# Mixture-of-experts rows: added onto the output by accumulating indirect transfers in place of a combine stage

## The chip, the cores and the metric

One core of one Trainium2 chip. The time is that of the device, in microseconds (us), as the median of three executions; one more execution was profiled. PE is TensorE, DVE VectorE, ACT ScalarE, POOL GpSimd, SP SyncE.

## What is computed

`x` is 8 x 512 rows (batch x channel) of 1024 values, in float32. A gated attention-like layer (long convolutions over the 1024 positions) is added to x; then a mixture of experts, gated likewise:

```python
scores = softmax(x @ G)                       # 4096 rows, 8 experts
value, indices = top_k(scores, 2)
w = one_hot(indices) weighted by value
gated = silu(x @ gate_w[e]) * (x @ up_w[e])   # 1024 -> 128, per expert
out = sum_e w[e] * (gated @ down_w[e])        # 128 -> 1024
lr = x @ lora_A[e]                            # 1024 -> 16
out = out + sum_e w[e] * (lr @ lora_B[e])     # 16 -> 1024
x = x + tanh(g_ffn) * out                     # x inside the products is layer-normed
```

So each of the 4096 rows gets two expert rows and two low-rank rows.

## The kernel before, in words

The rows are 32 tiles (NT) of 128 rows by 1024 (L). Precise products are three products in the type float32r, of a high part and a low part (the rest after rounding) of each operand: high x high, low x high, high x low. Each engine has its own program; semaphores order them. There are four stages, each a block of its own that all engines leave together.

*Attention* (`attend`, lines 85 to 743). A loop over 32 tiles. PE does the convolutions (lines 628 to 630), transposes, and for each tile a projection (`project`, line 699) of the normed rows on 136 columns (AC): the low-rank matrices of all experts (128) and the 8 router columns. The high and low columns lie side by side, so a pair of products has 272 and 136 columns; `take_small` (line 440, ACT) and `take_lr` (line 554, DVE) put the result into the tile `lr`. SP stores the new x (`x1`, line 238) and the normed rows (`normed`, line 244) in DRAM. Beside that a thirty-second of the expert weights per tile (768 columns) is loaded, split by ACT (line 419) and POOL (line 313), and stored as `whi` and `wlo`.

*Routing* (`route_tokens`, line 817). DVE computes softmax, the two best experts and their weights `wt` in a chain in which each operation waits for the one before (`link`); PE counts the rows of each expert (lines 1008 to 1019); DVE gives every chosen row a place. Places are cut into 72 slots (SLOTS) of 128 rows, each slot of a single expert, an expert's last one padded. Products of indicator tiles (lines 948 to 1037) give for each slot the list of its rows, `token`. POOL multiplies the low-rank values by `wt` (line 987); PE transposes them in four groups (line 1025), ACT and DVE take their high and low parts. SP loads the weights of the first two experts. POOL issues the first two gathers of rows (line 812).

*Slots* (`experts_on_slots`, line 1043). For each of 72 slots: POOL gathers 128 normed rows of 4 KB by an indirect transfer into one of two buffers; PE transposes them (line 1192), ACT and DVE take high and low parts (lines 1117, 1153), PE multiplies by the gate and up weights (lines 1204 to 1206: 8 chunks x 3 products of 256 columns), ACT applies silu (line 1125), DVE multiplies (line 1166), PE transposes (line 1227), ACT and DVE take parts (1129, 1170), PE multiplies by the down weights (lines 1218 to 1220: 2 x 3 products of 512 columns) into D, ACT and DVE each copy a half to `made` (lines 1135, 1160; two buffers), and POOL stores it in DRAM (line 1095). On PE the order within slot k is: transposes of slot k+1, first product of k, second product of k-1, transpose of k's h. POOL's order is gather k+3, store k-1. The second product waits until D of the slot before is copied out, and a copy out until the store of two slots before has landed. SP waits until an expert's slots are done, then loads the weights of the next but one (line 774), two loads at a time, and after them tiles of x1 for the last stage (`Base.load`, line 798).

*Combine* (`combine`, line 1264). For each tile POOL picks by two indirect transfers the two made rows of each of the 128 rows (line 1299), PE multiplies the 128 weighted low-rank values by the low-rank B matrices (lines 1326 to 1328), DVE adds that to the tile of x1 (line 1310) and then both picks times their weights (line 1314), and SP stores the tile (line 1289).

Of the kernel before, what the change touches and what calls it, by code (L numbers as in the profile page):

```python
# [68 lines left out]
class Constants:  # L69


    def __init__(self, nc, ctx, g_xattn, g_ffn, ident, order, utri, ones, iota, grid, number):
# [5 lines left out]
        self.grid = sb("grid", [P, SLOTS])  # L78
        self.number = sb("number", [P, NT])
# [5 lines left out]
def attend(nc, lr, constants, x_d, c_d, k_d, dskip_d, ag_d, w_d, khi_d, klo_d, kshi_d, kslo_d, x1_d, normed_d, whi_d, wlo_d):  # L85
# [3 lines left out]
    with ctx:  # L89
# [29 lines left out]
        ag = sb("ag", [P, NC, AC])  # L119
        p_small = sb("p_small", [P, AC])  # L120
        ag_parts = sb("ag_parts", [P, NC, 2, AC], F32R)
        w_raw, w_hi, w_lo = sb("w_raw", [P, WQ]), sb("w_hi", [P, WQ], F32R), sb("w_lo", [P, WQ], F32R)
# [69 lines left out]
        with nc.Block() as block:  # L192

            @block.sync
            def _(eng):
# [31 lines left out]
                def body(i, p, first=False, last=False):  # L227
# [9 lines left out]
                    if not first:  # L237
                        eng.dma_start(x1_d[i - 1], x_new[1 - p][:]).then_inc(x_out[1 - p], 16)
# [23 lines left out]
                eng.dma_start(x1_d[NT - 1], x_new[1][:]).then_inc(x_out[1], 16)  # L262
# [78 lines left out]
            def _(eng):  # L341
# [98 lines left out]
                def take_small(i):  # L440
                    eng.wait_ge(ag_ready, i + 1)
                    if not (isinstance(i, int) and i < 1):
                        eng.wait_ge(lr_done, i)
                    nc.scalar.copy(p_small[:], XP[:, AC:2 * AC]).then_inc(small_done, 1)

# [47 lines left out]
            def _(eng):  # L493
# [60 lines left out]
                def take_lr(i):  # L554
                    eng.wait_ge(ag_ready, i + 1)
                    at = slice(i, i + 1) if isinstance(i, int) else bass.ds(i, 1)
                    to = lr[:, at, :].rearrange("p o n -> p (o n)")
                    eng.wait_ge(small_done, i + 1)
                    nc.vector.tensor_tensor(to, XP[:, 0:AC], p_small[:], ALU.add).then_inc(lr_done, 1)

# [63 lines left out]
            def _(eng):  # L624
# [121 lines left out]
class Chosen:  # L746


    def __init__(self, nc, ctx):
        sb = lambda n, s, dt=F32: ctx.enter_context(nc.sbuf_tensor(n, s, dt))  # L750
        self.lt_hi = sb("lt_hi", [P, TOKENS], F32R)
        self.lt_lo = sb("lt_lo", [P, TOKENS], F32R)
        self.row = sb("row", [P, 2, NT], mybir.dt.uint32)
        self.w = sb("wsel", [P, 2, NT])
        self.token = sb("token", [P, SLOTS], mybir.dt.uint32)
        self.table = sb("table", [P, 2, SLOTS], mybir.dt.int32)
# [3 lines left out]
class Weights:  # L760


    def __init__(self, nc, ctx):
        sb = lambda n, s, dt=F32: ctx.enter_context(nc.sbuf_tensor(n, s, dt))
        self.hi = sb("wt_hi", [P, 2, WC], F32R)
        self.lo = sb("wt_lo", [P, 2, WC], F32R)
        self.landed = ctx.enter_context(nc.semaphore("weights_landed"))

    def load(self, eng, whi_d, wlo_d, e, singly=False):

        for q in range(NT // E):
            cols = slice(q * WQ, (q + 1) * WQ)
            for part, d in ((self.hi, whi_d), (self.lo, wlo_d)):
                eng.dma_start(part[:, e % 2, cols].bitcast(F32), d[NT // E * e + q]).then_inc(self.landed, 16)
            if singly:
                eng.wait_ge(self.landed, LANDED * e + 32 * (q + 1))


class Base:


    def __init__(self, nc, ctx, lr, weights, rows):
        sb = lambda n, s, dt=F32: ctx.enter_context(nc.sbuf_tensor(n, s, dt))
        sem = lambda n: ctx.enter_context(nc.semaphore(n))
        own = NB - NT * AC // L - 2 * (WC // L)
        self.tiles = sb("base", [P, own, L])

        self.at = [self.tiles[:, t, :] for t in range(own)]
        self.at += [view(lr[:], [[1, L]], t * L) for t in range(NT * AC // L)]
        self.at += [part[:, (E - 2) % 2, t * L:(t + 1) * L].bitcast(F32) for part in (weights.hi, weights.lo) for t in range(WC // L)]  # L790

        self.at += [part[:, (E - 1) % 2, t * L:(t + 1) * L].bitcast(F32) for part in (weights.hi, weights.lo) for t in range(WC // L)]
        self.at += [b[:] for b in rows.buffer]
        self.late = [sem(f"late_in{i}") for i in range(NT - NB)]
        self.lb, self.lb_hi, self.lb_lo = sb("lb", [P, L]), sb("lb_hi", [P, L], F32R), sb("lb_lo", [P, L], F32R)
        self.landed, self.lb_in, self.lb_high = sem("base_landed"), sem("lb_in"), sem("lb_high")

    def load(self, eng, x1_d, tiles):
        for t in tiles:
            eng.dma_start(self.at[t], x1_d[t]).then_inc(self.landed, 16)  # L800
            eng.wait_ge(self.landed, 16 * t + 16)
# [15 lines left out]
def route_tokens(nc, keep, weights, rows, lr, constants, normed_d, whi_d, wlo_d):  # L817

    ctx = ExitStack()
    with ctx:  # L820
# [19 lines left out]
        is_slot = sb("is_slot", [P, 2, NT, SLOTS])  # L840
        groups = sb("groups", [P, NT // GT, E], F32R)
        slot_number = sb("slot_number", [P, 2, NT, SLOTS], F32R)
        ended = sb("ended", [P, SLOTS, E])
        expert = sb("expert", [P, SLOTS])
        CNT, IDX = ps("CNT", [P, HALF]), ps("IDX", [P, HALF])
        TOT = CNT[:, NT * E:(NT + 1) * E]
        LT = [ps(f"LT{p}", [P, L]) for p in range(3)]
        LG = NT * P // L
# [8 lines left out]
        lw_done = sem("lw_done")  # L857
        lt_done = sem("lt_done")
        lthi_done, ltlo_done = sem("lthi_done"), sem("ltlo_done")
        at = {}  # L860

        with nc.Block() as block:

            @block.sync
            def _(eng):
                for e in range(2):
                    weights.load(eng, whi_d, wlo_d, e)
                eng.wait_ge(weights.landed, 2 * LANDED)

            @block.vector  # L870
            def _(eng):
# [16 lines left out]
                def low(g):  # L888
                    eng.wait_ge(lthi_done, g + 1)
                    V.tensor_tensor(keep.lt_lo[:, L * g:L * (g + 1)], LT[g % 3][:], keep.lt_hi[:, L * g:L * (g + 1)].bitcast(F32),  # L890
                                    ALU.subtract).then_inc(ltlo_done, 1)

# [6 lines left out]
                lg = lr[:, :, ER:AC]  # L899
# [40 lines left out]
                V.tensor_copy(keep.row[:], place[:])  # L940
# [6 lines left out]
                for c in range(2):  # L947
                    step(V.tensor_tensor(is_slot[:, c], slot_f[:, c, :].rearrange("p (t o) -> p t o", o=1).to_broadcast([P, NT, SLOTS]),
                                         grid[:].rearrange("p (o s) -> p o s", o=1).to_broadcast([P, NT, SLOTS]), ALU.is_equal),
                         "slot%d" % c)  # L950
                    for half in range(2):
# [5 lines left out]
                low(0)  # L957

                link(V.tensor_tensor(ended[:], grid[:].rearrange("p (s o) -> p s o", o=1).to_broadcast([P, SLOTS, E]),
                                     end.rearrange("p (o e) -> p o e", o=1).to_broadcast([P, SLOTS, E]), ALU.is_ge))  # L960
# [433 lines left out]
```

## Time and profile before

| what | us |
|---|---|
| median of three executions (1623.1 to 1625.71) | 1625.39 |
| the profiled execution, its own time | 1624.56 |
| its span, first to last instruction | 1622.7 |
| PE busy in it (90%) | 1457.9 |
| DVE busy (77%) | 1251.0 |
| POOL busy (66%) | 1072.0 |
| ACT busy (47%) | 760.1 |

The mean granted clock of PE is 0.947 of full. The page divides the span in 40 slices of 40.6 us and gives tenths of busy time in each; the views by stretch give the same in chosen stretches. In timelines, matmuls overlap: the length of one is its time from start to result, and the distance between the starts of two is what each costs. A line of several instructions (x8) is merged.

### The profile page before, as it was taken

The numbers are of one execution on the slowest core, as the hardware profiler recorded it, in microseconds if no ns is written. First come the engines' busy times: TensorE is split into PE (matmuls) and PEld (weight loads), VectorE is DVE, ScalarE is ACT, GpSimd is POOL, SyncE is SP. The second block draws the span as 40 slices with busy tenths as digits, with TensorE's granted clock in tenths as the row PEclk, the third lists the DMA queues.
The fourth block names the chain that finished last, engine by engine and source line by source line (L and its number), as shares of the span: only waits on it lengthen the run. The fifth ranks groups of instructions, "written<-read, shape, count | busy, mean of one in ns | idle before, by whom it ended". The sixth has DMA issues, their size and how long they took to land. (4 is left out here: it accounts for less than half of the span.)

```text
span 1622.7 us, 32674 instructions
## 1 busy us (share of the span) xinstructions
PE 1457.9 (90%) x10532; PEld 1393.6 (86%) x10533; DVE 1251.0 (77%) x1799; ACT 760.1 (47%) x1297; POOL 1072.0 (66%) x761
## 2 busy tenths in 40 slices
PE   3999999999999999999999997369999999995553
PEld 3999999999999999999999997369999989894331
DVE  3999999999999999999999996854444444444798
ACT  5555655655656656656656652123333333330000
POOL 6989889889889889889889881332322323224454
PEclk9999999999999999999999998569999999997577
DMA  6766766766766766766766761426888888867998
GB/s 199 212 200 212 224 198 211 225 202 206 228 191 215 230 200 204 226 198 209 233 198 202 231 197 75 156 79 219 300 301 311 302 292 299 278 232 259 404 379 343
DMA packets 119598, 376.40 MB, mean 232 GB/s; under 512 B 14032, under 2 KB 14544, under 8 KB 119568
## 3 DMA queue, kind: packets, MB, share of 16 engines
q1 hardware_dynamic: 89616, 266.96, 51.7%
q0 software_dynamic: 29952, 109.07, 19.1%
q8 instruction: 16, 0.26, 0.1%
q14 instruction: 14, 0.11, 0.0%
HBM read 261.74 MB, written 114.23 MB: 232 GB/s over the span
## 5 line engine op out<-in xcount | busy, mean ns | idle before, releaser
L527 DVE TENSOR_REDUCE oT<-z 128x128 f32<-128x1280 f32 x256 | 380.4, 1486 | 7.8
L628 PE MATMUL Y<-kvhi,t_hi 128*128 128x288 f32 x1280 | 381.7, 298 | 0.0
L629 PE MATMUL Y<-kvlo,t_hi 128*128 128x288 f32 x1280 | 378.0, 295 | 0.0
L630 PE MATMUL Y<-kvhi,t_lo 128*128 128x288 f32 x1280 | 377.3, 295 | 0.0
L302 POOL TENSOR_TENSOR kvlo<-kv,kvhi 128x1152 fp32r<-128x1152 f32 x128 | 340.7, 2684 | 0.0
L285 POOL TENSOR_TENSOR kv<-cT 128x768 f32<-128x768 f32 x128 | 238.2, 1861 | 9.0 <-DMA cT<-in_c 9.0
L629 PEld LDWEIGHTS Y<-kvlo,t_hi 128*128 128x128 f32 x1280 | 241.2, 188 | 0.0
L630 PEld LDWEIGHTS Y<-kvhi,t_lo 128*128 128x128 f32 x1280 | 241.1, 188 | 0.0
L628 PEld LDWEIGHTS Y<-kvhi,t_hi 128*128 128x128 f32 x1280 | 240.8, 188 | 0.0
L510 DVE TENSOR_TENSOR z<-Y,qT 128x512 f32<-128x512 f32 x256 | 177.1, 692 | 50.5 <-PE Y L630 41.8
L1095 POOL DMA_DIRECT2D made_rows<-made x72 | 41.0, 569 | 252.8 <-DVE made L1160 246.7
L1204 PE MATMUL GU<-wt_hi,xu_hi 128*128 x576 | 169.1, 294 | 0.0
L1205 PE MATMUL GU<-wt_hi,xu_lo 128*128 x576 | 163.1, 283 | 0.0
L1206 PE MATMUL GU<-wt_lo,xu_hi 128*128 x576 | 163.0, 283 | 0.0
L628 PE MATMUL Y<-kvhi,u_hi 128*128 128x288 f32 x512 | 155.3, 303 | 0.0
L296 POOL TENSOR_TENSOR diff<-kv 128x576 f32<-128x576 f32 x64 | 91.9, 1435 | 91.6 <-ACT kv L346 91.5
L630 PE MATMUL Y<-kvhi,u_lo 128*128 128x288 f32 x512 | 151.1, 295 | 0.0
L629 PE MATMUL Y<-kvlo,u_hi 128*128 128x288 f32 x512 | 150.8, 295 | 0.0
L1153 DVE TENSOR_TENSOR xu_lo<-XU,xu_hi 128x1024 fp32r<-128x1024 f32 x72 | 88.2, 1225 | 77.5 <-ACT xu_hi L1117 76.1
L357 ACT CAST kvhi<-kv 128x1152 fp32r<-128x1152 f32 x128 | 140.7, 1149 | 0.0
L513 DVE TENSOR_TENSOR z<-Y,qT 128x384 f32<-128x384 f32 x256 | 140.3, 548 | 0.0
L506 DVE TENSOR_TENSOR Y<-Y,common 128x576 f32<-128x576 f32 x128 | 97.6, 763 | 31.0 <-PE Y L630 31.0
(173 smaller groups left out, 3537.0 us busy)
## 6 DMA issues: line engine op xcount, KB each, us to landing
made_rows<-made POOLq DMA_DIRECT2D x72, 512.0 KB
cT<-in_c SPq DMA_DIRECT2D x32, 768.0 KB, 8.1
t_hi<-khi SPq DMA_DIRECT2D x64, 384.0 KB, 3.7
t_lo<-klo SPq DMA_DIRECT2D x64, 384.0 KB, 5.1
u_hi<-kshi SPq DMA_DIRECT2D x64, 320.0 KB, 5.9
u_lo<-kslo SPq DMA_DIRECT2D x64, 320.0 KB, 6.8
x_nat<-in_x SPq DMA_DIRECT2D x32, 512.0 KB, 4.1
x<-x_new SPq DMA_DIRECT2D x32, 512.0 KB, 4.9
```

The costliest lines, as they stand in the source:

```text
L285: nc.gpsimd.tensor_tensor(view(o, [[YC, NC // 2], [IB, ND - 1], [1, IB]], IB), view(cc, [[WR, NC // 2], [0, ND - 1], [1, IB]]), view(cc, [ ...
L302: nc.gpsimd.tensor_tensor(kvlo[h][:, c0:c0 + NC // 2, :], kv[:, c0:c0 + NC // 2, :], kvhi[h][:, c0:c0 + NC // 2, :].bitcast(F32), ALU.subt ...
L357: nc.scalar.copy(kvhi[h][:, c0:c0 + NC // 2, :], kv[:, c0:c0 + NC // 2, :]).then_inc(kvhi_done, 1)
L510: nc.vector.tensor_tensor(view(zz, [[ZC, 2], [2 * SK, ND], [2, IB]]), view(y, [[HALF, 2], [IB, ND], [1, IB]]), view(q, [[WR, 2], [0, ND], ...
L513: nc.vector.tensor_tensor(view(zz, [[ZC, 2], [2 * IB, ND - 1], [2, IB]], 1), view(y, [[HALF, 2], [IB, ND - 1], [1, IB]], IB), view(q, [[WR ...
L527: nc.vector.tensor_reduce(oT[p][:, 2 * r:2 * r + 2, h * IB:(h + 1) * IB], view(z[s][:], [[ZC, 2], [2, IB], [2 * IB, ZS], [1, 2]]), AX.XY, ...
L628: nc.tensor.matmul(out, w_hi[:, w], m_hi[:, c, :], start=start, stop=False)
L629: nc.tensor.matmul(out, w_hi[:, w], m_lo[:, c, :], start=False, stop=False)
L630: return nc.tensor.matmul(out, w_lo[:, w], m_hi[:, c, :], start=False, stop=stop)
L1204: nc.tensor.matmul(out, xt_hi[p][:, c, :], wh, start=c == 0, stop=False)
L1205: nc.tensor.matmul(out, xt_lo[p][:, c, :], wh, start=False, stop=False)
L1206: mm = nc.tensor.matmul(out, xt_hi[p][:, c, :], wl, start=False, stop=c == NC - 1)
```

## The change

- The projection in attention keeps only the 8 router columns (pairs of 16 and 8). The new x is stored at once in the output tensor, which has one tile more, a spare one.
- The low-rank A matrix of each expert joins its gate and up weights (272 columns, KF), its B matrix comes as three blocks (high, high, low) on partitions 0, 32 and 64 of `lora_b`. The weight pieces per tile are 832 columns instead of 768.
- In a slot the 16 low-rank values are copied three times beside h, transposed by a second transpose, split on DVE, and multiplied by `lora_b` in one product of 512 columns per half, added in D.
- The routing weights `wt` go to DRAM; POOL gathers for each slot its 128 weights (`row_weights`), and the copies out multiply by them.
- POOL adds the made rows onto the rows of the output by an indirect transfer with `compute_op=ALU.add` (`scatter`), each waiting for the whole of the one before. Padding rows go to the spare tile.
- The combine, `Base`, and the parts of routing that weighted and transposed the low-rank values go. There are 71 slots.

```diff
@@ -50,15 +50,17 @@
 HALF = 512
 E, F, R = 8, 128, 16
-ER = E * R
-AC = ER + E
-WC = NC * 2 * F + L
+ST = 32
+KF = 2 * F + R
+WC = NC * KF + L
 WQ = E * WC // NT
+BQ = R * L // P * E // NT
+WT = WQ + BQ
 TOKENS = NT * P
 GT = 4
-NB = 24
-LANDED = 32 * NT // E
-SLOTS = 2 * TOKENS // P + E
+LANDED = 32 * NT // E + 48
...
-                        nc.tensor.matmul(XP[:, 0:2 * AC], n2_hi[:, c, :], ag_parts[:, c].rearrange("p o n -> p (o n)"),
+                        nc.tensor.matmul(XP[:, 0:2 * E], n2_hi[:, c, :], ag_parts[:, c].rearrange("p o n -> p (o n)"),
                                          start=c == 0, stop=False)
-                        mm = nc.tensor.matmul(XP[:, 0:AC], n2_lo[:, c, :], ag_parts[:, c, 0, :], start=False, stop=c == NC - 1)
+                        mm = nc.tensor.matmul(XP[:, 0:E], n2_lo[:, c, :], ag_parts[:, c, 0, :], start=False, stop=c == NC - 1)
                     mm.then_inc(ag_ready, 1)
...
     def load(self, eng, whi_d, wlo_d, e, singly=False):
+        for n, d in enumerate((whi_d, whi_d, wlo_d)):
+            to = self.lb[n * ST:n * ST + R, e % 2, :].bitcast(F32).rearrange("r (m q n) -> r m q n", m=P // R, n=BQ)
+            part = bass.AP(tensor=d.tensor, offset=d.offset + NT // E * e * P * WT + WQ,
+                           ap=[[P // R * WT, R], [WT, P // R], [P * WT, NT // E], [1, BQ]])
+            eng.dma_start(to, part).then_inc(self.landed, 16)
+        if singly:
+            eng.wait_ge(self.landed, LANDED * e + 48)
         for q in range(NT // E):
             cols = slice(q * WQ, (q + 1) * WQ)
             for part, d in ((self.hi, whi_d), (self.lo, wlo_d)):
-                eng.dma_start(part[:, e % 2, cols].bitcast(F32), d[NT // E * e + q]).then_inc(self.landed, 16)
+                eng.dma_start(part[:, e % 2, cols].bitcast(F32), d[NT // E * e + q, :, 0:WQ]).then_inc(self.landed, 16)
...
+                V.memset(weights.lb[:].bitcast(F32), 0.0).then_inc(weights.lb_zero, 1)
...
-                for c in range(2):
-                    V.tensor_scalar(keep.w[:, c, :], top[c][:], gt[:, 0:1], None, ALU.mult)
...
+                V.tensor_scalar(keep.token[:], IDX[:, 0:SG], -1.0, 0.0, ALU.add, ALU.max).then_inc(token_done, 1)
+                link(V.tensor_scalar(found[:], IDX[:, 0:SG], -1.0, 0.0, ALU.add, ALU.max))
+                V.scalar_tensor_tensor(out=keep.weight_at[:], in0=found[:], scalar=float(E), in1=expert[:], op0=ALU.mult, op1=ALU.add)
+                V.scalar_tensor_tensor(out=keep.dest[:], in0=IDX[:, 0:SG], scalar=-1.0, in1=spare[:], op0=ALU.add, op1=ALU.add)
...
+                eng.wait_ge(weights.lb_zero, 1)
+                for e in range(2):
+                    weights.load(eng, whi_d, wlo_d, e)
+                eng.dma_start(spare_d, normed_d[0:P, :]).then_inc(spare_out, 16)
+                eng.wait_ge(rt, at["weights"])
+                eng.dma_start(weight_d, wt[:]).then_inc(weight_out, 16)
+                eng.wait_ge(weights.landed, 2 * LANDED)
+                eng.wait_ge(spare_out, 16)
+                eng.wait_ge(weight_out, 16)
...
-                eng.wait_ge(rt, at["weights"])
-                lora = lr[:, :, 0:ER].rearrange("p t (e r) -> p t e r", e=E)
-                nc.gpsimd.tensor_tensor(lora, lora, wt[:].rearrange("p t (e o) -> p t e o", o=1).to_broadcast([P, NT, E, R]),
-                                        ALU.mult).then_inc(lw_done, 1)
...
-                eng.dma_start(base.lb[:], lb_d).then_inc(base.lb_in, 16)
                     weights.load(eng, whi_d, wlo_d, x, singly=True)
-                    base.load(eng, x1_d, range((x - 2) * early // (E - 2), (x - 1) * early // (E - 2)))
...
+                def row_weights(k):
+                    p = k % 2
+                    if k > 1:
+                        eng.wait_ge(d_out[0], k - 1)
+                        eng.wait_ge(d_out[1], k - 1)
+                    eng.indirect_dma_start(out=wrow[p][:], out_offset=None, in_=weight_d,
+                                           in_offset=bass.IndirectOffsetOnAxis(ap=keep.weight_at[:, k:k + 1], axis=0)) \
+                        .then_inc(w_in[p], 16)
+
+                def scatter(k):
                     eng.wait_ge(d_out[0], k + 1)
                     eng.wait_ge(d_out[1], k + 1)
-                    eng.dma_start(made_d[k], made[k % 2][:]).then_inc(made_out[k % 2], 16)
-
-
+                    if k:
+                        eng.wait_ge(scattered, 16 * k)
+                    eng.indirect_dma_start(out=rows_d,
+                                           out_offset=bass.IndirectOffsetOnAxis(ap=keep.dest[:, k:k + 1], axis=0),
+                                           in_=made[k % 2][:], in_offset=None, compute_op=ALU.add).then_inc(scattered, 16)
...
                         eng.wait_ge(xt_ready, k + 2)
                         rows.gather(eng, keep, normed_d, k + 3)
                     if k:
-                        store(k - 1)
-                store(SLOTS - 1)
+                        scatter(k - 1)
+                        if k + 1 < SLOTS:
+                            row_weights(k + 1)
+                scatter(SLOTS - 1)
+                eng.wait_ge(scattered, 16 * SLOTS)
...
-                    nc.scalar.activation(h[p][:], GU[p][:, 0:F], ACT.Silu).then_inc(silu_done, 1)
+                    nc.scalar.copy(view(h[p][:], [[ST, 3], [1, R]], F),
+                                   view(GU[p][:], [[0, 3], [1, R]], 2 * F)).then_inc(lr_done, 1)
+                    nc.scalar.activation(h[p][:, 0:F], GU[p][:, 0:F], ACT.Silu).then_inc(silu_done, 1)
...
-                    nc.scalar.copy(ht_hi[p][:], HT[:, 0:P]).then_inc(hhi_done, 1)
+                    nc.scalar.copy(ht_hi[p][:], HT[:, 0:2 * P]).then_inc(hhi_done, 1)
+                    eng.wait_ge(w_in[p], 8 * (k - p) + 16)
                     if not (isinstance(k, int) and k < 2):
-                        eng.wait_ge(made_out[p], 8 * (k - p))
-                    nc.scalar.copy(made[p][:, 0:HALF], D[0][:]).then_inc(d_out[0], 1)
+                        eng.wait_ge(scattered, 16 * (k - 1))
+                    nc.scalar.mul(made[p][:, 0:HALF], D[0][:], wrow[p][:, 0:1]).then_inc(d_out[0], 1)
...
-                    nc.vector.tensor_copy(made[p][:, HALF:L], D[1][:]).then_inc(d_out[1], 1)
+                        eng.wait_ge(scattered, 16 * (k - 1))
+                    nc.vector.tensor_scalar(made[p][:, HALF:L], D[1][:], wrow[p][:, 0:1], None, ALU.mult).then_inc(d_out[1], 1)
...
-                    nc.vector.tensor_tensor(ht_lo[p][:], HT[:, 0:P], ht_hi[p][:].bitcast(F32),
-                                            ALU.subtract).then_inc(hlo_done, 1)
-
+                    nc.vector.tensor_tensor(ht_lo[p][:], HT[:, 0:P], ht_hi[p][:, 0:P].bitcast(F32), ALU.subtract)
+                    nc.vector.tensor_tensor(ht_hi[p][ST:2 * ST, P:2 * P], HT[ST:2 * ST, P:2 * P],
+                                            ht_hi[p][ST:2 * ST, P:2 * P].bitcast(F32), ALU.subtract).then_inc(hlo_done, 1)
...
-                    out = GU[p][:, 0:2 * F]
+                        eng.wait_ge(lr_done, k - 1)
+                    out = GU[p][:, 0:KF]
...
-                        nc.tensor.matmul(D[c][:], ht_hi[p][:], wh, start=True, stop=False)
+                        lb = weights.lb[:, bass.ds(odd, 1), part].rearrange("p o n -> p (o n)")
+                        nc.tensor.matmul(D[c][:], ht_hi[p][:, 0:P], wh, start=True, stop=False)
                         nc.tensor.matmul(D[c][:], ht_lo[p][:], wh, start=False, stop=False)
-                        mm = nc.tensor.matmul(D[c][:], ht_hi[p][:], wl, start=False, stop=True)
+                        nc.tensor.matmul(D[c][:], ht_hi[p][:, 0:P], wl, start=False, stop=False)
+                        mm = nc.tensor.matmul(D[c][:], ht_hi[p][:, P:2 * P], lb, start=False, stop=True)
                     mm.then_inc(d_ready, 1)
...
+                    eng.wait_ge(lr_done, k + 1)
-                    nc.tensor.transpose(HT[:, 0:P], h[p][:], ident[:]).then_inc(ht_ready, 1)
+                    nc.tensor.transpose(HT[:, 0:P], h[p][:, 0:F], ident[:])
+                    nc.tensor.transpose(HT[:, P:2 * P], h[p][:, F:2 * F], ident[:]).then_inc(ht_ready, 1)
```

## Rows read from the trace of the kernel before

**Rows 1.** Busy time by stretch: start:end, length, engines, clock, DMA share, GB/s:

```profile
500.00:600.00 100.00, 99.45 (x767) 98.78 (x766) 91.53 (x137) 60.63 (x99) 89.80 (x56) 1.00 0.72 219
1003.00:1077.00 74.00, 32.49 (x150) 30.59 (x148) 51.26 (x68) 10.87 (x18) 25.64 (x7) 0.55 0.31 114
1077.00:1469.20 392.20, 383.65 (x2808) 356.25 (x2808) 181.15 (x289) 149.56 (x290) 108.29 (x141) 0.99 0.79 270
1469.20:1622.70 153.50, 75.65 (x192) 48.18 (x192) 118.62 (x96) 0.00 (x0) 73.88 (x65) 0.69 0.94 359
```

**Rows 2.** The chain of waits that ended last, by line:

```profile
by line: DMA pick<-made_rows,row 5.4%; DVE base L1314 1.0%; POOL pick L1299 0.7%; issue 0.5%; DVE wt_lo L1314 0.3%; DVE wt_hi L1314 0.3%; DVE lr L1314 0.3%; DVE slot_rows L1314 0.2%; POOLq L1280 0.1%; DVE base L1310 0.1%; DVE lr L1310 0.1%;
```

**Rows 3.** Timeline of PE in attention, a projection: start, length (us), instruction:

```profile
493.30 0.33 PE L704 MATMUL XP<-ag_parts,n_hi 128*128 128x272 f32 x1
...
494.72 0.34 PE L704 MATMUL XP<-ag_parts,n_hi 128*128 128x272 f32 x1
```

**Rows 4.** Timeline of weight loads in routing, half clock:

```profile
1049.39 3.49 PEld L1037 LDWEIGHTS IDX<-slot_number,is_row 128*128 128x128 f32 x16 [8.48 <-POOL slot_number L994]
```

**Rows 5.** Timeline of routing, DVE, POOL and PE:

```profile
1029.50 7.40 DVE L925 TENSOR_SCALAR wsel<-top,gt 128x32 f32<-128x32 f32 x2
...
1029.54 7.17 POOL L987 TENSOR_TENSOR lr<-lr,wt 128x4096 f32<-128x4096 f32 x1 [49.93 <-DVE wt L922]
...
1031.42 0.35 PE L1019 MATMUL CNT<-sums,ones_r 128*128 128x8 f32 x1
...
1036.84 0.07 DVE L927 MEMSET cum<- 128x9 f32 x1
```

**Rows 6.** Line 572, a clearing on DVE: min/median/max in ns:

```profile
L572 DVE MEMSET z<- x1: 1125/1125/1125, 8.6 to 8.6; 128x1280 f32 x1
```

**Rows 7.** Timeline of two expert slots:

```profile
1250.49 0.40 PE L1219 MATMUL DD<-wt_hi,ht_lo 128*128 x1
...
1251.19 0.39 PE L1219 MATMUL DD<-wt_hi,ht_lo 128*128 x1
...
1251.95 0.69 DVE L1160 COPY made<-DD 128x512 f32<-128x512 f32 x1 [0.88 <-PE DD L1220]
...
1253.19 0.57 POOL L1095 DMA_DIRECT2D made_rows<-made  x1 [3.41 <-DVE made L1160]
...
1254.08 0.28 PE L1204 MATMUL GU<-wt_hi,xu_hi 128*128 x1
...
1255.16 0.28 PE L1204 MATMUL GU<-wt_hi,xu_hi 128*128 x1
...
1257.03 1.04 PE L1192 MATMUL XU<-const_ident,slot_rows 128*128 128x128 f32 x8
...
1258.45 0.57 POOL L1095 DMA_DIRECT2D made_rows<-made  x1 [3.43 <-DVE made L1160]
```

**Rows 8.** Lines 812 and 1299, the gathers of rows and the picks, landing times last:

```profile
L812 POOL DMA_INDIRECT slot_rows<-normed,token x72: 936/964/1425, 1068.9 to 1447.1; - x72
...
DMA to landing us min/median/max: 6.0/7.1/11.6
```

**Rows 9.** Last store of a slot: its issue, POOL after it, the DMA's stretch:

```profile
1469.20 0.53 POOL L1095 DMA_DIRECT2D made_rows<-made  x1 [2.39 <-DVE made L1160]
...
L1074 POOLq COMPARE_BRANCH  x1: 43/43/43, 1472.1 to 1472.1; - x1
...
L1074 POOLq DRAIN  x1: 2682/2682/2682, 1472.3 to 1472.3; - x1
...
1470.20:1471.60 1.40, 0.00 (x0) 0.00 (x0) 0.00 (x0) 0.00 (x0) 0.00 (x0) 0.50 0.91 375
```

**Rows 10.** A store landing alone (line 264), and SP's waits in the slots:

```profile
DMA to landing us min/median/max: 2.6/2.6/2.6
...
SPq L774 <- DMA wt_lo<-wlo: 106.8, 18, 8.1
...
SPq L800 <- DMA base<-x: 49.4, 10, 5.7
```

More of the change, by code:

```diff
@@ L750, in __init__ @@
         sb = lambda n, s, dt=F32: ctx.enter_context(nc.sbuf_tensor(n, s, dt))
[L751 to L756, printed above, removed]
+        U32 = mybir.dt.uint32
+        self.token, self.dest = sb("token", [P, SG], U32), sb("dest", [P, SG], U32)
+        self.weight_at = sb("weight_at", [P, SG], U32)
+        self.table = sb("table", [P, 2, SG], mybir.dt.int32)
         self.ends = sb("ends", [P, E], mybir.dt.int32)
@@ L773, in load @@
             for part, d in ((self.hi, whi_d), (self.lo, wlo_d)):
-                eng.dma_start(part[:, e % 2, cols].bitcast(F32), d[NT // E * e + q]).then_inc(self.landed, 16)
+                eng.dma_start(part[:, e % 2, cols].bitcast(F32), d[NT // E * e + q, :, 0:WQ]).then_inc(self.landed, 16)
             if singly:
[L776 to L801, printed above, removed]
+                eng.wait_ge(self.landed, LANDED * e + 48 + 32 * (q + 1))
 class Rows:
@@ L814, in gather, with route_tokens @@
             .then_inc(self.landed[k % 2], 16)
-def route_tokens(nc, keep, weights, rows, lr, constants, normed_d, whi_d, wlo_d):
+def route_tokens(nc, keep, weights, rows, logits, constants, normed_d, whi_d, wlo_d, weight_d, spare_d):
     ctx = ExitStack()
@@ L839, in route_tokens @@
         is_row = sb("is_row", [P, 2, NT, P], F32R)
-        is_slot = sb("is_slot", [P, 2, NT, SLOTS])
+        is_slot = sb("is_slot", [P, 2, NT, SG])
         groups = sb("groups", [P, NT // GT, E], F32R)
-        slot_number = sb("slot_number", [P, 2, NT, SLOTS], F32R)
-        ended = sb("ended", [P, SLOTS, E])
-        expert = sb("expert", [P, SLOTS])
+        slot_number = sb("slot_number", [P, 2, NT, SG], F32R)
+        ended = sb("ended", [P, SG, E])
+        expert, found, spare = sb("expert", [P, SG]), sb("found", [P, SG]), sb("spare", [P, SG])
         CNT, IDX = ps("CNT", [P, HALF]), ps("IDX", [P, HALF])
         TOT = CNT[:, NT * E:(NT + 1) * E]
-        LT = [ps(f"LT{p}", [P, L]) for p in range(3)]
-        LG = NT * P // L
         misc = sem("misc")
@@ L856, in route_tokens @@
         idx_done = sem("idx_done")
-        lw_done = sem("lw_done")
-        lt_done = sem("lt_done")
-        lthi_done, ltlo_done = sem("lthi_done"), sem("ltlo_done")
+        weight_out, spare_out = sem("weight_out"), sem("spare_out")
         at = {}
         with nc.Block() as block:
[L864 to L868, printed above, removed]
             @block.vector
@@ L886, in step @@
                     ins.then_inc(rt, 1)
[L888 to L891, printed above, removed]
                 def tokens(c):
@@ L956, in _ @@
                                              ALU.is_equal), "row%d%d" % (c, half))
-                low(0)
-                link(V.tensor_tensor(ended[:], grid[:].rearrange("p (s o) -> p s o", o=1).to_broadcast([P, SLOTS, E]),
-                                     end.rearrange("p (o e) -> p o e", o=1).to_broadcast([P, SLOTS, E]), ALU.is_ge))
+                link(V.tensor_tensor(ended[:], grid[:].rearrange("p (s o) -> p s o", o=1).to_broadcast([P, SG, E]),
+                                     end.rearrange("p (o e) -> p o e", o=1).to_broadcast([P, SG, E]), ALU.is_ge))
@@ L961, in _ @@
                 link(V.tensor_reduce(expert[:], ended[:], AX.X, ALU.add))
-                link(V.tensor_scalar(keep.table[:, 0, :], expert[:], float(E - 1), None, ALU.min))
+                link(V.tensor_scalar(expert[:], expert[:], float(E - 1), None, ALU.min))
+                link(V.tensor_copy(keep.table[:, 0, :], expert[:]))
                 link(V.tensor_scalar(keep.table[:, 1, :], keep.table[:, 0, :], 1, None, ALU.bitwise_and))
                 V.tensor_copy(keep.ends[:], end)
-                low(1)
@@ L1068, in experts_on_slots @@
         d_out = [sem(f"d_out{c}") for c in range(2)]
-        made_out = [sem(f"made_out{p}") for p in range(2)]
+        w_in = [sem(f"wrow_in{p}") for p in range(2)]
+        scattered = sem("scattered")
         def table(kind, k):
@@ L1332, in build @@
-def build(nc, x, c, k, dskip, g1, g2, ident, ag, w, lb, order, utri, ones, iota, grid, number, out):
+                slot(SLOTS - 1, 0, last=True)
+                finish(SLOTS - 1, 0)
+def build(nc, x, c, k, dskip, g1, g2, ident, ag, w, order, utri, ones, iota, grid, number, out):
     dram = lambda n, s: nc.dram_tensor(n, s, F32).ap()
```

209 lines of the change are left out of this document (68 added, 141 removed).

## The prediction

> **What bounds the kernel now.** The page gives PE as the busiest engine over the span, which says little of stages with different limits, so the busy time by stretch comes first [rows 1]. Attention runs to 1003 us with PE busy 99.45 of 100 us at a granted clock of 1.00 (the level of 2.4 GHz). Routing (1003 to 1077) is a chain of small DVE operations, PE mostly idle and its clock near 0.5 (1.2 GHz). The expert slots (1077 to 1469.2) have PE busy 383.65 of 392.20 us, DMA at 0.79. The combine (1469.2 to 1622.7, 153.5 us) has PE idle half the time and DMA at 0.94; the chain that ended last consists of its picks [rows 2]. So PE sets attention and slots, and DMA the combine, which the change drops.
>
> **Attention: nothing.** The projection behind each tile has eight pairs of products; their columns go from 272 and 136 to 16 and 8. I read what limits a pair. At full clock six pairs take 494.72 - 493.30 = 1.42 us, 0.237 per pair, 0.119 per product [rows 3]. At half clock 16 weight loads beside 72-column products take 3.49 us, 0.218 each [rows 4]; twice the clock makes that 0.109. A pair already costs about two weight loads, so fewer columns save 0 to 0.02 x 16 x 32 = 10 us; I take 0, since the rows differ by little. Each tile's expert weights grow from 768 to 832 columns: POOL's and ACT's work on them grows by 8%, some 0.2 us a tile, under PE's 99.45; uncovered it would be 5 us.
>
> The Trainium skill (TensorE: Matmul & The Clock Gate, Back-to-back issue gap) gives about 81 ns for a product and its weight load at 128 columns. By it the projection would save (0.119 - 0.081) x 16 x 32 = 19 us; the half-clock row speaks against so low a floor; the last rival holds this case.
>
> **Routing: -3.2 us.** POOL's multiplication of the low-rank values by the weights (7.17 us) goes, and with it the two DVE scalings that ran beside it, of which one waited for it; DVE's next link starts at 1036.84 though the counts it needs were there at 1031.42 + 0.35 [rows 5]. That is 5.0 us after a hop of 0.1. New ahead of everything on DVE is the zeroing of 2048 columns; at 1.125 us for 1280 [rows 6] it costs 1.8, and the first weight loads on SP wait for it too. -5.0 + 1.8 = -3.2. The later group transposes and subtractions ran under POOL. SP gets six small loads, a 512 KB copy and the store of token weights in 4096 runs of 32 bytes, for which no row has a price; it has from 1030 to the block's end at 1072 as cover. If it needs more, routing ends late by the excess.
>
> **Slots, PE's side: +49.4 us.** Two slots are 1258.45 - 1253.19 = 5.26 us apart; a 256-column product takes 1.08/9 = 0.120, a 512-column one 0.70/3 = 0.233, a transpose at most 1.04/8 = 0.13 [rows 7]. Added per slot: 24 products with 16 more columns, at (0.233 - 0.120)/256 per column 0.007 each, 0.17 us (none if the weight load covers them, twice that at most); two 512-column products, 0.47; one transpose, 0.13. The new period is 6.03 us; 71 x 6.03 - 72 x 5.26 = 428.1 - 378.7 = +49.4 (bounds +37 to +61). ACT's extra 48-column copy ahead of the silu lies under the second product, which precedes the transpose that needs it and grows by 0.47.
>
> **Slots, the scatter chain.** This is the doubtful term. Each accumulating scatter waits for the whole one before it, so issue to landing plus the hop back must fit in 6.03 us. POOL also issues a gather of row weights per slot: three issues of 0.96 [rows 8] are 2.9 us, which fits. Next gathers of rows queue behind them but are needed two slots later.
> The lower end is the last plain store: issued at 1469.20, POOL past its wait at 1472.1, so 2.9 us [rows 9]; the transfer itself is 0.91 of 1.4 us, 1.27 us, of that. The upper end is a read and then a write: 7.1 for a pick in the loaded combine [rows 8] and 2.9, 10.0 us. I take the store's row, nearest in direction and size, and add what differs: each row of the output is read as well as the made row, 1.3 more, and an indirect issue is 0.96 where the plain one is 0.57, 0.4 more. Landing 4.6 us; with the hop of 0.55 from DVE's end (1252.64) to POOL's issue [rows 7] 5.15 us. On an unloaded DMA this fits under 6.03.
> It is not always unloaded. A 512 KB store by SP lands in 2.6 us when alone, and for a load of that size in the slots SP waits 49.4/10 = 4.9 [rows 10], 2.3 more. The weights of six experts come in 24 rounds of 106.8/18 = 5.9 us [rows 10]; 4% more bytes and a small extra round each make about 164 us. In these the scatter takes 5.15 + 2.3 = 7.45, 1.4 over PE's period, for 164/7.45 = 22 slots: +31 us. D has one buffer and made two, so late scatters stop the copies out and then PE at its second product. The base loads (24 tiles) go; they kept DMA at 0.79, and without them the scatters' second read has room.
>
> The Trainium skill (Collectives: The Full Stack, The bandwidth ceiling) says that an adding DMA is slower only since it reads two sources, 32.35 against 62.28 GB/s. By it the 1.27 us become 2.44 and the forecast stands; no row here shows an adding DMA.
>
> **Combine: -153.5 + 7.7 us.** All after the last store's issue goes. In its place stand the last scatter's landing, 4.6, POOL's drain, 2.7 [rows 9], and 0.4 for hops.
>
> **Sum.** 1622.7 - 3.2 + 49.4 - 153.5 + 7.7 = 1523.1 with the scatters hidden; + 31 = 1554.1 us of span. The profiled execution took 1624.56, 1.9 over its span, and the median is 0.8 above that: 1557.
>
> **Rivals.**
> *Scatters hidden throughout* (0.30): they land in under 6 us even beside weight loads. For it: the removed base traffic. Against: 4.9 for a simple load. Result 1523 + 2.7 = 1526, between 1512 and 1538 by the bounds of PE's terms.
> *The scatter chain is the bound* (0.28), slower than before. Mechanism: an engine reads the old row and writes the sum one after the other, or adds slowly, so that every slot lasts as long as a scatter. It decides from an average period of 6.03 + (1622.7 - 1523.1)/71 = 7.43 us. With 8.2 the time is 1523 + 154 + 3 = 1680; with a pick's least time and a store, 6.0 + 2.9 + 0.55 = 9.45, it is 1769. For it: the rows lie scattered in the output, and a pick from scattered rows never lands in under 6.0 [rows 8]. Against: the store's 2.9, and that picks land in a full DMA.
> *Narrow projections do pay* (0.04): a product costs its columns alone. A pair of 24 columns would fall from 0.237 to near 0.02, up to 55 us over 32 tiles, and the forecast to about 1500. The half-clock weight loads speak against it.
>
> **Numbers.** Forecast 1557 with 0.38 (its own range 1538 to 1610), the hidden chain 0.30, the bound chain 0.28, the narrow projection 0.04. Of the bound chain about half lies under 1715, so 1512 to 1715 leaves out some 0.18. A measurement of this kernel tells about 0.2% from no change. Faster: 0.38 + 0.30 + 0.04 less 0.01 that the forecast's tail takes to the other side, 0.71; within 0.2%: 0.02, the strip about 7.43 us; slower 0.27.
>
> **What would show it.** Right: attention still ends near 1003 and the slots begin near 1074; the slot period is 6.0 us where SP loads nothing and 7 to 7.5 where it does, PE's idle time then standing before the second product, released by the copies out; scatters land in 4 to 5 us when alone; the end comes 8 us after the last scatter's issue. Wrong: a period above 6.1 in every slot with POOL always waiting for the scatter before (the bound chain), or a flat 6.0 throughout (hidden), or project products closer than 0.10 us.

## The result and the profile after

The changed kernel takes 1620.34 us (median of 20 runs, 1616.91 to 1624.91), the kernel before 1623.85 beside it (20 runs): ratio 0.9978, 95% interval 0.997 to 0.9986. The forecast was 1557. A whole stage of 153.5 us is gone and 3.5 us are gained, so the question is what took the rest. The profiled execution took 1619.27 us for a span of 1617.5.

Busy time by stretch in the changed kernel, with stretches cut as in [rows 1] (start:end, length, PE, PEld, DVE, ACT, POOL, granted clock, DMA share, GB/s): attention, routing, slots, and all behind the last scatter's issue.

```profile
500.00:600.00 100.00, 99.45 (x768) 98.69 (x766) 92.34 (x139) 60.23 (x100) 88.73 (x58) 1.00 0.69 214
997.00:1065.00 68.00, 24.69 (x110) 23.49 (x109) 41.84 (x69) 6.70 (x14) 18.94 (x7) 0.50 0.49 143
1065.00:1605.04 540.04, 449.80 (x2982) 409.73 (x2982) 201.83 (x355) 167.52 (x356) 247.03 (x210) 0.96 0.76 174
1605.04:1617.50 12.46, 0.00 (x0) 0.00 (x0) 0.00 (x0) 0.00 (x0) 1.57 (x1) 0.50 0.27 42
```

The slots now last 540.0 us where they lasted 392.2, and PE, busy 98% of them in [rows 1], is busy 83%. No other engine is near full, and DMA fell from 0.79 to 0.76. When nothing is busy, things wait for each other in turn. The chain that ended last, by engine and by line, as the page has it, names the scatter where [rows 2] had the picks:

```profile
DMA 28%; issue 4%; PE 1%; POOLq 0%; ACT 0%; DVE 0%; POOL 0%
DMA out<-made,dest 28%; POOLq L1061 0%; PE XU L1166 0%; PE GU L1179 0%; PE GU L1180 0%; PE GU L1181 0%; POOL out L1062 0%; ACT L1098 0%; DVE xu_lo L1125 0%; POOLq L1051 0%; ACT xu_hi L1088 0%; DVE made L1133 0%; PE DD L1198 0%; PE DD L1195 0%; PE DD L1197 0%
```

The waits of 1075 to 1600 us: total, times, longest.

```profile
POOL out L1062 <- DMA out<-made,dest: 218.2, 66, 6.8
...
PE XU L1166 <- DMA slot_rows<-normed,token: 71.8, 50, 4.8
```

The scatter itself: time of an issue on POOL in ns, and time from issue to landing.

```profile
L1062 POOL DMA_INDIRECT out<-made,dest x71: 1566/1606/1617, 1084.8 to 1605.0; - x71
...
DMA to landing us min/median/max: 5.8/6.4/10.1
```

66 of these scatters waited for the one before and for nothing later; the row of gathers that PE waits for (made 50 times) is told of below. The chain of waits in a quiet stretch (SP's loads are over) shows one turn of the ring, start and length in us:

```profile
1534.15 6.22 DMA out<-made,dest
1540.38 0.02 issue
1540.40 0.04 POOLq L1061
1540.44 0.54 issue
1540.98 0.02 POOLq L1051
1541.00 0.19 issue
1541.19 6.25 DMA out<-made,dest
```

6.22 from issue to landing and 0.8 back to the next issue: 7.04 us. From 1084.8 to 1605.04 there are 70 periods, 7.43 us on average, and this is the point at which the prediction's rival of a bound chain decides (7.43). PE's own period, where a slot happens not to wait, is in its timeline, first transposes of two slots:

```profile
1290.14 1.04 PE L1166 MATMUL XU<-const_ident,slot_rows 128*128 128x128 f32 x8
...
1296.08 1.04 PE L1166 MATMUL XU<-const_ident,slot_rows 128*128 128x128 f32 x8
```

5.94 us. So PE needs 5.94 us for a slot and then waits for the ring, that is, for the wait, the issue and the landing of one scatter after the other. Behind the last scatter (issue 1605.04) POOL gets past its wait 6.0 us later, and then its drain lasts 6.06 us, where [rows 9] had 2.68:

```profile
L1036 POOLq COMPARE_BRANCH  x1: 46/46/46, 1611.0 to 1611.0; - x1
L1036 POOLq DRAIN  x1: 6057/6057/6057, 1611.2 to 1611.2; - x1
```

### The profile page after: what moved, and what is told of

Its sections match the earlier page's. It is cut to its first block and busy times, and to the rows that moved or that the text cites. A ratio compares the mean times of both kernels' runs of the same rounds, so it can differ in the third digit from the quotient of the medians.

```text
span 1617.5 us, 32903 instructions
## 1 busy us (share of the span) xinstructions
PE 1438.4 (89%) x10482; PEld 1389.6 (86%) x10483; DVE 1141.3 (71%) x1770; ACT 774.1 (48%) x1359; POOL 1135.7 (70%) x765
## 5 line engine op out<-in xcount | busy, mean ns | idle before, releaser
L1062 POOL DMA_INDIRECT out<-made,dest x71 | 113.9, 1604 | 241.6 <-DMA out<-made,dest 223.3
L512 DVE TENSOR_TENSOR z<-Y,qT 128x512 f32<-128x512 f32 x256 | 176.8, 691 | 50.4 <-PE Y L632 41.5
L1179 PE MATMUL GU<-wt_hi,xu_hi 128*128 x568 | 174.8, 308 | 0.0
L1181 PE MATMUL GU<-wt_lo,xu_hi 128*128 x568 | 168.1, 296 | 0.0
L1180 PE MATMUL GU<-wt_hi,xu_lo 128*128 x568 | 167.7, 295 | 0.0
L1166 PE MATMUL XU<-const_ident,slot_rows 128*128 128x128 f32 x568 | 83.1, 292 | 82.9 <-DMA slot_rows<-normed,token 71.8
L1166 PEld LDWEIGHTS XU<-const_ident,slot_rows 128*128 128x128 f32 x568 | 67.0, 148 | 95.8 <-DMA slot_rows<-normed,token 50.0
```

The costliest lines, as they stand in the source:

```text
L512: nc.vector.tensor_tensor(view(zz, [[ZC, 2], [2 * SK, ND], [2, IB]]), view(y, [[HALF, 2], [IB, ND], [1, IB]]), view(q, [[WR, 2], [0, ND], ...
L1166: mm = nc.tensor.transpose(XT[:, c * P:(c + 1) * P], xr[p][:, c * P:(c + 1) * P], ident[:])
L1179: nc.tensor.matmul(out, xt_hi[p][:, c, :], wh, start=c == 0, stop=False)
L1180: nc.tensor.matmul(out, xt_lo[p][:, c, :], wh, start=False, stop=False)
L1181: mm = nc.tensor.matmul(out, xt_hi[p][:, c, :], wl, start=False, stop=c == NC - 1)
```

## The experiments

Theory: the ring of serial scatters is the bound, and loads lengthen it only in part. Rivals: the DMA engines' throughput, the weight loads, the 128 scattered rows themselves.

**No serial wait, two targets** (e4_two_targets). The same transfers, odd slots onto another tensor; a scatter waits for the one two before.

```diff
-   if k:
-       eng.wait_ge(scattered, 16 * k)
-   eng.indirect_dma_start(out=rows_d,
+   if k > 1:
+       eng.wait_ge(scattered[k % 2], 8 * (k - k % 2))
+   eng.indirect_dma_start(out=(rows_d, other_d)[k % 2],
...
```

> Edit: odd slots add onto another tensor, so a scatter never waits for the one before it, only for the one two before (left out: the odd slots' part of the output). Same transfers, same bytes. Theory (serial chain): 1512 to 1545 us, within 8 us of the kernel that waits at a change of expert alone. Rival (DMA throughput): above 1600 us. If adding onto the same tensor in quick succession is itself slow, this one is faster than that kernel by more than 15 us.

Measured: 1520.96 us, ratio 0.9366 (0.9336 to 0.9397). The slots by stretch:

```profile
1065.70:1508.34 442.64, 430.42 (x2982) 397.99 (x2982) 201.85 (x355) 167.68 (x356) 247.03 (x211) 0.99 0.89 211
1508.34:1520.90 12.56, 0.00 (x0) 0.00 (x0) 0.00 (x0) 0.00 (x0) 1.56 (x1) 0.55 0.38 64
```

442.6 us with PE busy 97% of them: PE is the bound again, and the predicted length of hidden slots, 392.2 + 49.4 = 441.6, is met. The DMA engines carry 211 GB/s here and 174 in the changed kernel, so throughput was not the limit. The wait costs 1620 - 1521 = 99 us. The other half of the expectation, within 8 us of the kernel that waits at a change of expert alone, missed: that kernel, shown below, is 42 us slower. That is the sign the expectation set for a slow addition onto the same tensor; what the 42 us are is taken up there.

**No weight loads for experts 2 to 7** (e3_no_loads).

```diff
-   for x in range(2, E):
-       eng.wait_ge(d_ready, eng.value_load(keep.ends[0:1, x - 2:x - 1], min_val=1, max_val=SLOTS))
-       weights.load(eng, whi_d, wlo_d, x, singly=True)
+   eng.wait_ge(d_ready, 1)
...
-   eng.wait_ge(weights.landed, LANDED * e + LANDED)
+   eng.wait_ge(weights.landed, 2 * LANDED)
```

> Edit: the weights of experts 2 to 7 are not loaded (left out: slots of these experts compute with the first two experts' weights). Theory (the chain, of which loads slow only a part): the period falls from 7.43 us to the 7.1 of an unloaded chain, 71 x 0.33 = 23 us less: 1590 to 1600 us. Rival (contention with weight loads is what makes the scatters late): the period falls to PE's 5.94 and the time to 1512 to 1530 us.

Measured: 1597.06 us, ratio 0.9833 (0.9816 to 0.9849), inside the theory's range. Scatters and landings:

```profile
L1059 POOL DMA_INDIRECT out<-made,dest x71: 1566/1606/1617, 1084.8 to 1582.8; - x71
...
DMA to landing us min/median/max: 5.8/6.2/7.6
```

(1582.8 - 1084.8)/70 = 7.11 us with no load beside it. The loads are worth 0.32 us a slot, 22 us; the prediction gave them 31, all that it added for late scatters. The rest of the 99, some 77 us, is a ring that is too long even alone.

**A write in place of the addition** (e2_plain_write), the serial wait kept.

```diff
-   in_=made[k % 2][:], in_offset=None, compute_op=ALU.add)
+   in_=made[k % 2][:], in_offset=None)
```

> Edit: the indirect transfer writes and does not add (left out: the sums of the output), its serial wait is kept. If the adding (a read before the write) makes the landing of 6.3 us, issue to landing falls to 4 to 4.5 us and the period to 6.0: 1515 to 1545 us. Rival (the indirect form and the 128 scattered rows cost it): issue to landing stays at 5.8 us or more and the time within 1 per cent of 1620.

Measured: 1521.82 us, ratio 0.9362 (0.9344 to 0.938). POOL's scatters, issues in ns:

```profile
L1062 POOL DMA_INDIRECT out<-made,dest x71: 979/982/993, 1088.2 to 1508.5; - x71
```

The last links of the chain (start, length):

```profile
1504.34 3.33 DMA out<-made,dest
...
1507.74 0.76 issue
1508.49 0.98 POOL out L1062
```

The time is inside the expected range, the landing below its 4 to 4.5. It is 3.33 us from the issue, alone: the sum of the plain store's 2.9 and 0.4 for an indirect issue with which the prediction began. Writing to scattered rows costs nothing beyond that sum. The addition is what costs: 0.98 us of issue become 1.61, and 3.33 of landing become 5.84, in the last wait of the changed kernel, alone as well (the same wait took 5.99 and 5.83 in two other kernels here):

```profile
1598.38 5.84 DMA out<-made,dest
```

**Half of each row** (e7_half_columns). Same 128 rows, 512 columns each.

```diff
-   eng.indirect_dma_start(out=rows_d,
+   eng.indirect_dma_start(out=rows_d.rearrange("r (a l) -> (r a) l", a=2),
...
-                          in_=made[k % 2][:], in_offset=None, compute_op=ALU.add)
+                          in_=made[k % 2][:, 0:HALF], in_offset=None, compute_op=ALU.add)
```

> Edit: a scatter adds only the first 512 columns of each row, at rows of half the length (left out: the rest of the output); same number of rows, serial wait kept. If what adding costs goes by bytes: issue to landing 4.3 to 4.8 us, the period PE's, 1518 to 1535 us. If it goes by rows (128 descriptors, each a read and then a write): 5.8 us or more, 1590 us or more.

Measured: 1517.73 us, ratio 0.9344 (0.9323 to 0.9364), 0.3 us under the range for a cost by bytes. The scatters' issues in ns:

```profile
L1062 POOL DMA_INDIRECT out<-made,dest x71: 1567/1607/1620, 1087.0 to 1504.7; - x71
```

The last two landings of its chain. The first had only the gather of a slot's weights issued behind it, the second nothing:

```profile
1494.02 4.58 DMA out<-made,dest
...
1499.41 4.50 DMA out<-made,dest
```

The issue costs the same 1.6 us, so it doesn't go by bytes (the number of rows was not varied); the landing, alone, falls from 5.84 to 4.50. If the rest is linear in bytes, which two sizes can't show, a whole row set takes 2 x 1.34 = 2.7 us of transfer and 3.2 are fixed, half of these POOL's issue. The plain store's transfer was at most 1.4 us [rows 9], and 1.27 by the prediction. The Trainium skill (Collectives: The Full Stack, The bandwidth ceiling) puts the adding phase of a ring collective at about half the rate of the copying one, since an addition reads two sources. No collective runs here, but by the linear split 2.7 against 1.3 is near that ratio. What the ratio leaves out are the issue's 0.6 us, and about half a microsecond that stays unplaced.

**The operand of the projection wide again** (e6_wide_project): 272 and 136 columns, zeros in the added ones.

```diff
+WIDE = 136
...
-   ag_parts = sb("ag_parts", [P, NC, 2, E], F32R)
+   ag_parts = sb("ag_parts", [P, NC, 2, WIDE], F32R)
...
-   nc.tensor.matmul(XP[:, 0:2 * E], n2_hi[:, c, :], ag_parts[:, c].rearrange("p o n -> p (o n)"),
+   nc.tensor.matmul(XP[:, 0:2 * WIDE], n2_hi[:, c, :], ag_parts[:, c].rearrange("p o n -> p (o n)"),
...
```

> Edit: the narrow projection's operand is padded with zeros to 136 columns, so that a pair of products is again 272 and 136 columns wide; nothing else. Theory (columns made the attention 7.6 us shorter): it ends at 1004.5 again and the whole is 7 to 8 us longer, 1627 to 1629 us. Rival (another part of the change made it shorter, such as the small copies behind the projection): the time stays within 2 us of 1620.

Measured: 1620.1 us (1615.02 to 1624.5, 6 runs), ratio 0.9967 (0.9947 to 0.9986). By the time, 7 to 8 us more are ruled out: they would put the ratio at 1.002, above the interval. An effect of 3 us can't be seen, since the changed kernel's own runs spread over 8 us. The traces are sharper. DVE's read of the accumulator behind each tile's residual, ns, and starts of the first and last of 32. The kernel before:

```profile
L541 DVE DVE_READ_ACCUMULATOR x_new<-OP,gt,x_nat x32: 81/84/85, 65.1 to 1004.5; 128x1 f32 x32
```

The changed kernel:

```profile
L543 DVE DVE_READ_ACCUMULATOR x_new<-OP,gt,x_nat x32: 80/82/85, 60.6 to 997.0; 128x1 f32 x32
```

The changed kernel with the wide operand:

```profile
L546 DVE DVE_READ_ACCUMULATOR x_new<-OP,gt,x_nat x32: 80/82/85, 62.4 to 1001.7; 128x1 f32 x32
```

31 tiles take 939.4, 936.4 and 939.3 us. The columns are worth 3.0 us and no more; both theories were half right. (The nine other kernels with the narrow projection took 936.3 or 936.4 here.) The other 4.5 us of the 7.5 lie ahead of the first tile, of which up to 2.2 may be chance, since those nine had their first read between 61.0 and 62.8. The wide kernel still loads the narrow matrix, and its first read, 62.4, is among them. Before its first tile ScalarE waits for the projection's matrix, which was 17 times as wide. Its timeline before:

```profile
12.03 0.20 ACT L451 ACTIVATE gt<-const_g_xattn 128x1 f32<-128x1 f32 x1 [5.32 <-DMA ag<-in_ag]
```

And in the changed kernel, 2.95 us earlier:

```profile
9.08 0.20 ACT L453 ACTIVATE gt<-const_g_xattn 128x1 f32<-128x1 f32 x1 [2.01 <-DMA ag<-in_ag]
```

**Wait only where rows can meet** (e1_same_expert). Slots of one expert hold different tokens, so their scatters can't meet; the serial wait is needed at a change of expert and among the empty slots, which all use the spare rows. DVE computes, behind the routing, the number that each slot's copy has to wait for.

```diff
     def scatter(k):
-        if k:
-            eng.wait_ge(scattered, 16 * k)
...
     def copy_out(k, p):
         eng.wait_ge(d_ready, k + 1)
         eng.wait_ge(w_in[p], 8 * (k - p) + 16)
...
-            eng.wait_ge(scattered, 16 * (k - 1))
...
+                eng.wait_ge(scattered[p], 8 * (k - p))
+            eng.wait_ge(scattered[1 - p], eng.value_load(table(2, k), min_val=1, max_val=16 * SLOTS))
```

> Edit: a scatter waits for the one before it only where the expert changes (and among the empty slots at the end), since rows of one expert never meet; everything else waits for the scatter two before. Theory (the serial chain of scatters is the bound): the period falls from 7.43 us to PE's own 5.94, 71 x 1.49 = 106 us less, some of it kept where weight loads slow the gathers: 1512 to 1545 us. Rival (the DMA engines cannot carry the slots' traffic any faster): two scatters in flight each take 8 to 14 us instead of 6.3, the period stays above 7.2, the time above 1600.

Measured: 1563.16 us, ratio 0.9635 (0.9601 to 0.967). The direction holds, the size missed: 18 us above the range. The read of the number from memory to a register on VectorE's queue, which stands ahead of each copy, is the suspect (ns, min/median/max); the next two kernels move it:

```profile
L1146 DVEq TENSOR_LOAD <-table x70: 301/1146/1625, 1093.9 to 1543.2; - x70
```

**The read on POOL** (e5_wait_on_pool), **or a stage ahead on ScalarE** (e8_wait_on_act), whose edit against the kernel above is, in ScalarE's part (the kernel that reads on POOL also got a one-element addition there, behind the wait):

```diff
         high(k + 1, 1 - p)
+        least[0] = eng.value_load(table(2, k - 1), min_val=1, max_val=16 * SLOTS)
...
     def copy_out(k, p):
...
+        eng.wait_ge(scattered[1 - p], least[0])
```

> Edit: as the kernel that waits for the scatter before only at a change of expert, but the number to wait for is read and waited for on POOL instead of in VectorE's copy, where reading it held VectorE for 3.0 us a slot (the made half came 1.75 us after ScalarE's). Theory (the 42 us by which that kernel is slower than the one with two targets are the read ahead of the copy): POOL has some 2.5 us a slot to spare, reading costs it about 1.8, which makes 6.0 to 6.3 us of POOL a slot beside PE's 5.94: 1525 to 1550 us. Rival (the true waits at the seven changes of expert and the four slots at the end cost the 42 us): it stays at 1563 within 5.

> Edit: the same wait in ScalarE's copy, the number read a stage ahead, where ScalarE waits 2.1 us for the first product anyway. Theory (the read is what costs): 1521 to 1535 us, near the kernel with two targets (1521). Rival (the true waits cost): 1563 within 5.

Measured: 1544.0 us, ratio 0.9484 (0.9445 to 0.9523), and 1541.01, ratio 0.9485 (0.9462 to 0.9509). On POOL the read takes (ns)

```profile
L1073 POOLq TENSOR_LOAD <-table x70: 282/288/1059, 1091.5 to 1526.2; - x70
```

0.29 us, less than the 1.8 that the expectation gave it. Some 20 of the 42 us over the kernel with two targets were the read. The other 20 missed the expectation for ScalarE (1521 to 1535), which had counted them as nothing. ScalarE's waits for a scatter (total, times, longest):

```profile
ACT made L1125 <- DMA out<-made,dest: 51.2, 13, 5.9
```

These waits explain only a part. The scatters of the kernel with two targets (its even ones) and of this one, first and last start:

```profile
L1062 POOL DMA_INDIRECT out<-made,dest x36: 1566/1610/1617, 1085.4 to 1508.3; - x36
L1073 POOL DMA_INDIRECT out<-made,dest x71: 1566/1606/1618, 1090.2 to 1526.5; - x71
```

The last scatter comes 18.2 us later, and the starts of all 71 in both timelines say where. The first one already comes 4.8 us later; the slots begin 2.1 later, most of it behind the operations that DVE got in routing, and in the first slots PE's granted clock rises later (0.53 against 0.79 in the second 5 us of the slots). The first three periods are 1.2 us longer together, the last three (the empty slots) 6.1. The seven changes of expert cost 2.0 together, 0.3 each: the period at a change is 7.3 to 8.6 us, but the next is 4.6, so most of the wait is caught up. The last 4.0 us lie in periods without such a wait; their cause is open. In quiet stretches the period is 5.93 to 5.97 as with two targets, so adding onto the same tensor is not slow.

**Two sets of spare rows** (e9_two_spares), for even and odd slots (`bank` is the old number plus 128 for odd ones), beside the same kernel without (e8_again).

```diff
-   link(V.tensor_scalar(spare[:], IDX[:, 0:SG], 0.0, number[:, NT:NT + 1], ALU.is_equal, ALU.mult))
+   link(V.scalar_tensor_tensor(out=spare[:], in0=IDX[:, 0:SG], scalar=0.0, in1=bank[:], op0=ALU.is_equal, op1=ALU.mult))
```

> Edit: the kernel with the wait in ScalarE's copy, and a second set of 128 spare rows, taken in turn by even and odd slots, so that the three empty slots at the end no longer wait for each other; only the first slots and the seven changes of expert still do. Theory (each true wait costs what the chain of 7.1 us has over the period of 5.94, plus what stands behind it): the last three scatters are 5.9 and less instead of 6.9 us apart, 3 to 6 us less: 1534 to 1538 us. Rival (the rest over the kernel with two targets, 1521 us, comes from the weight loads beside two scatters in flight): no difference above 2 us.

> The kernel with the wait in ScalarE's copy once more, unchanged, to stand beside the one with two sets of spare rows on the same chip: 1541 us within 3.

Measured: 1536.6 us, ratio 0.9458 (0.9434 to 0.9483), against 1545.15, ratio 0.951 (0.9486 to 0.9534). The second came 1 us above what was expected of it. The gain is 8.5 us against it and 4.4 against the first measurement of the same kernel; ScalarE's waits fall to

```profile
ACT made L1127 <- DMA out<-made,dest: 33.9, 9, 4.6
```

nine of them, as many as there are first slots (two) and changes of expert (seven). The last three scatters are issued at 1513.65, 1518.55 and 1522.42, 4.9 and 3.9 us apart, as in the kernel with two targets (4.9 and 3.9). Of what is left over that kernel, 14.1 us at the last scatter, 6.3 stand before the first scatter and 1.2 at the seven changes. This is the fastest kernel here with the whole computation: 5.4% below before.

## Why the prediction was wrong

Its steps against the profiled execution (before, spans: 1622.7; after: 1617.5):

- **Attention, 0 us: measured -7.5.** The bound (10 us) held for the columns, which gave 3.0, though its sum is wrong: the 0.02 us are per pair, so 8 x 32 of them give 5 us. At full clock the narrow products are 0.11 us apart, so the 19 us that 0.081 us a product would have given did not come. The rival of a product that costs its columns alone (up to 55 us) is out. The step that was not thought of is the start: a smaller first load lets ScalarE begin its first tile 3.0 us earlier and shortens two operations on that operand.
- **Routing, -3.2: measured -4.5** (72.5 to 68.0 us from the last tile's accumulator to the slots). The clearing cost the 1.76 that [rows 6] gave; the link behind the counts came 5.0 us nearer, as said; 0.45 us of smaller operations on the logits and 0.8 in the tail, neither thought of, give the other 1.3. The store in short runs landed after 12.0 us, far inside its cover.
- **Slots, PE's side, +49.4: measured +50.4** with the scatters out of the way (442.64 - 392.20). A period of 6.03 was predicted and 5.94 read where nothing waits; over that kernel's 70 periods the mean is 6.04. So the sum is right partly by luck: PE's own work grew by less, and waits of some 7 us fill the difference.
- **Slots, the scatter chain, +31: measured +97.** Here is the failed step: "Landing 4.6 us; with the hop of 0.55 ... 5.15 us. On an unloaded DMA this fits under 6.03." The first half of that sum was right, 3.3 us for an indirect write. What adding puts on top was taken as 1.3 us of reading. It is 2.5: 0.6 more of issue, some 1.4 of transfer by the linear split, and about half a microsecond besides. In mid-slots, with gathers issued behind it, a landing takes another 0.4; which of the gathers costs that is not shown. Landing in mid-slots is thus 6.2 to 6.3 us and the hop back is 0.8, since the way from a landing on POOL's queue to the next issue passes two instructions of the queue and 0.73 us without any in the profile. 7.1 instead of 5.15; against 6.03 the sign of the difference turns, and a term for 22 slots becomes one for all 71: 75 of the 97 us. The other 22 are the weight loads, for which 31 stood: right in mechanism.
- **Combine, -153.5 + 7.7: measured -153.5 + 12.5.** Landing 6.0 for 4.6, drain 6.06 for 2.7.
- **Sum.** -7.5 - 4.5 + 50.4 + 97.4 - 141.0 = -5.2, and 1622.7 - 5.2 = 1617.5, the span after.
- **Place of the idle time.** It was expected before the second product. It stands ahead of the first transposes: POOL sits in the scatter's wait with the gathers of the next rows queued behind, so rows come late, though the scatters are the cause (POOL's 218 us). The gathers of a slot's weights queue there too, and ScalarE's copy out waited for them 22 times, 55.6 us in all.

The rivals, by what the runs made of them: *hidden throughout*, 1526, is the kernel with two targets, 1521; *the bound chain* is what happened, at 7.43, which is its point of decision, so that gain and loss nearly cancel; that they do is chance. Its mechanism (every slot lasts as long as a scatter) is right; its price, 8.2 or more, was too high: the 9.45 took a pick's 6.0 for the read, and the 8.2 names no row. The argument for it, scattered rows, does not hold for writing: written without an addition the same rows land in 3.3 us.

## What to carry to other kernels

A serial wait makes latency the bound, however idle the engines are: compare issue to landing plus the hop back with the period of the work, and ask how far the ratio of the two is from one before trusting a term that depends on its sign. Where the sum is close, look first at whether the wait is needed each time; here rows of one expert can't meet, and waiting at nine places instead of 70 gave 84 us, and a wait that is followed by slots without one is mostly caught up (0.3 us each at the changes of expert). Take away the wait with a second target before improving what waits: that one run gave the price of the chain and the next bound.

## What the runs showed of the hardware that was not expected

- An indirect transfer that adds holds POOL 1.61 us for its issue, whether its 128 rows are 2 or 4 KB long; one that writes 128 rows of 4 KB holds it 0.98.
- Alone, 128 rows of 4 KB land 3.33 us from the issue when written and 5.84 when added; 128 rows of 2 KB, added, in 4.5 us.
- Adding transfers that need not wait for each other kept a mean period of 6.04 us beside the weight loads, at a DMA share of 0.89 and 211 GB/s.
- Reading a number from memory into a register took 1.15 us (median) on VectorE's queue, 0.29 on POOL's and 0.28 on ScalarE's; why was not tried.
- POOL's drain at the end lasted 6.06 us, 2.68 before. With a write in place of the addition it lasted 8.39, and the end is as far behind the last issue (12.1 us), so adding isn't the cause; what is stays open.
